# A low-rank weight built in three fp32r passes, with its factors split two phases earlier, in a decoder layer

**Profile.** One profiled execution on the slowest core, in us unless ns is written; L12 is line 12 of the kernel. 1 busy time (PEld: TensorE's weight loads), 2 busy tenths in 40 slices (PEclk: granted clock), 3 DMA queues, 4 the chain that ended last, 5 costly groups with the idle time before them and its releaser, 6 DMA issues. The chain is left out here.

```text
span 3450.9 us, 47117 instructions
## 1 busy us (share of the span) xinstructions
PE 3320.2 (96%) x17332; PEld 2590.7 (75%) x17332; DVE 1470.4 (43%) x2359; ACT 1199.3 (35%) x2414; POOL 1601.9 (46%) x1015
## 2 busy tenths in 40 slices
PE   6999999999999999999999869999999999989999
PEld 5777777777777777877777657777777777763587
DVE  3232242322342223332322336666665666652353
ACT  3223232232332323332222235554554555540110
POOL 3767667576775767754343323333433333320000
PEclk9999999999999999999999989999999999988999
DMA  4333344333434333343232067777677677633141
GB/s 158 118 116 115 118 138 141 116 115 118 137 102 155 116 118 113 128 159 97 73 109 73 31 244 217 221 228 233 197 217 243 208 208 222 204 114 147 37 146 74
DMA packets 165327, 502.54 MB, mean 146 GB/s; under 512 B 20400, under 2 KB 20528, under 8 KB 165176
## 3 DMA queue, kind: packets, MB, share of 16 engines
q1 hardware_dynamic: 162872, 492.06, 45.0%
q10 hardware_dynamic: 2304, 8.39, 0.6%
HBM read 416.48 MB, written 83.89 MB: 145 GB/s over the span
## 5 line engine op out<-in xcount | busy, mean ns | idle before, releaser
L53 PE MATMUL sa_u<-sa_ln_xh,sa_wh 128*128 128x512 f32 x1536 | 628.3, 409 | 4.1 <-DVE sa_ln_xl L258 4.1
L54 PE MATMUL sa_u<-sa_ln_xl,sa_wh 128*128 128x512 f32 x1536 | 599.7, 390 | 0.0
L55 PE MATMUL sa_u<-sa_ln_xh,sa_wl 128*128 128x512 f32 x1536 | 599.3, 390 | 0.0
L455 POOL TENSOR_TENSOR sa_wl<-sa_wraw,sa_wh 128x1024 fp32r<-128x1024 f32 x192 | 460.5, 2403 | 276.3 <-ACT sa_wh L628 276.3
L498 POOL TENSOR_TENSOR sa_pl<-sa_praw,sa_ph 128x1024 fp32r<-128x1024 f32 x128 | 318.3, 2521 | 448.4 <-ACT sa_ph L671 448.4
L1070 POOL TENSOR_TENSOR ca_probs<-ca_probs,ca_inv 128x512 f32<-128x512 f32 x256 | 267.2, 1053 | 555.3 <-DVE ca_inv L1437 555.2
L53 PE MATMUL sa_pr<-sa_ph,sa_oh 128*128 128x512 f32 x1024 | 428.5, 418 | 0.1
L758 DVE TENSOR_TENSOR sa_ol<-sa_o,sa_oh 128x512 fp32r<-128x512 f32 x128 | 88.5, 692 | 741.2 <-ACT sa_oh L683 741.2
L54 PE MATMUL sa_pr<-sa_pl,sa_oh 128*128 128x512 f32 x1024 | 400.5, 391 | 0.0
L55 PE MATMUL sa_pr<-sa_ph,sa_ol 128*128 128x512 f32 x1024 | 400.1, 391 | 0.0
L766 DVE TENSOR_TENSOR sa_acc<-sa_pr,sa_acc 128x512 f32<-128x512 f32 x256 | 176.5, 691 | 508.0 <-PE sa_pr L55 507.7
(11 more groups left out here) (183 smaller groups left out, 5651.7 us busy)
## 6 DMA issues: line engine op xcount, KB each, us to landing
sa_wraw<-in_wqkv SPq DMA_DIRECT2D x192, 512.0 KB, 3.6
sa_praw<-in_wproj SPq DMA_DIRECT2D x128, 512.0 KB, 3.6
ca_wh<-w_folded_hi SPq DMA_DIRECT2D x96, 512.0 KB, 5.1
ca_wl<-w_folded_lo SPq DMA_DIRECT2D x96, 512.0 KB, 6.6
ca_kstack<-k_parts SPq DMA_DIRECT2D x192, 128.0 KB, 3.4
ca_qstack<-q_parts SPq DMA_DIRECT2D x96, 256.0 KB, 5.6
ca_owraw<-in_wo SPq DMA_DIRECT2D x32, 512.0 KB, 3.7
sa_raw<-in_w_turned SPq DMA_DIRECT2D x24, 512.0 KB, 6.3
```

The costliest lines, as they stand in the source:

```text
L53: nc.tensor.matmul(out, ah, bh, start=(first and i == 0), stop=False)
L54: nc.tensor.matmul(out, ah, bl, start=False, stop=False)
L55: ins = nc.tensor.matmul(out, al, bh, start=False, stop=(last and i == len(parts) - 1))
L455: nc.gpsimd.tensor_tensor(wl[:, u % 3], wraw[:, u % 3], f32(wh[:, u % 3]), ALU.subtract).then_inc(w_split, 1)
```

**Starting point.**

| what | value |
|---|---|
| time, median of 3 | 3446.28 us (3443.0 to 3452.0) |
| the profiled execution, its own time | 3452.59 us |
| its span in the trace | 3450.9 us |
| PE busy | 3320.2 us (96%) |
| PEld, DVE, ACT, POOL busy | 2590.7, 1470.4, 1199.3, 1601.9 us |
| mean granted TensorE clock | 0.98 of full speed |
| moved by DMA | 502.54 MB, mean 146 GB/s |

**Task.**

```python
x = x + self_attention(layernorm(x), w_qkv, w_proj)         # 16 x 128 tokens, width 1024
x = x + cross_attention(layernorm(x), ctx, ...)             # q, k, v mixed by `interference`, output + bo
s_head = relu(S_top * alpha + beta)                         # 64 values
W_head = U_top * s_head[None, :] @ Vh_top
W_tail = U_tail * S_tail[None, :] @ Vh_tail                 # rank 960
Bm     = U_tail_r * S_tail_r[None, :]                       # rank 4
delta  = Bm * relu(D)[None, :] @ R @ Vh_tail_r
W_eff  = W_head + W_tail + delta                            # 1024 x 1024
x = x + einsum('bsi,oi->bso', layernorm(x), W_eff) + bias
```

**Modification.** In the last block of self-attention every step now also takes one tile of `uT` and one of `vh` through `raw`: `uT` is scaled by DVE, both are split by ACT and POOL, and both parts are stored to DRAM (`u_hi`, `u_lo`, `v_hi`, `v_lo`). The scale column `s_sb` is prepared in the first phase. The feed-forward phase no longer scales; it loads the parts and multiplies in three passes. The high and low parts of the 4-row `delta` factors are stacked at rows 0, 32 and 64 of 96-row tiles, and one fp32r matmul per piece adds them. `v`'s first 512 columns and `u`'s first three tiles are loaded during cross-attention, into buffers that both phases share; the second 512 columns of `v` are loaded over the first when PE has used them. Storing of `x2` is waited for in the feed-forward phase where its loads need it, no longer at the end of cross-attention. Cross-attention loads the residual tiles 1 to 3 and the next block's tiles one step earlier or later than before, and its first block waits for the context in pairs. In the feed-forward phase the first block's normalisation stands ahead of the splitting of the pieces on DVE and ACT.

```diff
@@ constants_phase @@
+            top = s_sb[0:R_TOP, 0:1]
+
+            nc.vector.tensor_scalar(top, top, ab[:, 0:1], ab[:, 1:2], ALU.mult, ALU.add).then_inc(mix_steps, 1)
+            dve.wait_ge(mix_steps, 8)
+            nc.vector.tensor_scalar(top, top, 0.0, None, ALU.max)
@@ class Step @@
         self.steady = steady
+        self.splits = attn and not steady
@@ self_attention_phase, sync @@
+            def load_factor(s, i):
+                if s.splits:
+                    sp.wait_ge(fold_split, tile_number(s, i))
+                    sp.dma_start(raw[:], tile_of(factors[i], s.attn_g)).then_inc(raw_loaded, 16)
+
+            def store_factor(s, i):
+                if s.splits:
+                    sp.wait_ge(fold_split, tile_number(s, i + 1))
+                    sp.dma_start(tile_of(factors_hi[i], s.attn_g), f32(foldh[:])).then_inc(fold_stored, 16)
+                    sp.dma_start(tile_of(factors_lo[i], s.attn_g), f32(foldl[:])).then_inc(fold_stored, 16)
+
             def step(s):
+                load_factor(s, 0)
                 if s.steady:
                     sp.wait_ge(mix_steps, s.m * MIXES + MIXES)
                     sp.dma_start(raw[:], tile_of(w_turned, s.m)).then_inc(raw_loaded, 16)
@@ -419,8 +448,14 @@
                     sp.wait_ge(ln.turned, s.b * ln.GROUPS + ln.GROUPS)
                     load_x(s.b + 1)
                 if s.nxt:
-                    for u in range(U):
+                    for u in range(3):
                         weights(s.next_g, s.n + 1, u)
+                store_factor(s, 0)
+                load_factor(s, 1)
+                if s.nxt:
+                    for u in range(3, U):
+                        weights(s.next_g, s.n + 1, u)
+                store_factor(s, 1)
@@ self_attention_phase, gpsimd @@
+            def low_factor(s, i):
+                if not s.splits:
+                    return
+                pool.wait_ge(fold_hi, tile_number(s, i + 1))
+                nc.gpsimd.tensor_tensor(foldl[:], raw[:], f32(foldh[:]), ALU.subtract).then_inc(fold_split, 1)
+
             def step(s):
                 if s.attn:
                     for h in range(QPG):
@@ -505,10 +546,13 @@
                     mix_rows(s, 1, [0, 1])
                     weights(s.n, 5)
                     mix_rows(s, 1, [2, 3])
+                low_factor(s, 0)
                 if s.nxt:
                     weights(s.n + 1, 0)
                     fold_low(s)
                     weights(s.n + 1, 1)
+                low_factor(s, 1)
+                if s.nxt:
                     weights(s.n + 1, 2)
@@ self_attention_phase, scalar @@
+                def high_factor(i):
+                    if not s.splits:
+                        return
+                    if i == 0:
+                        act.wait_ge(raw_scaled, m + (1 - FOLDS))
+                    else:
+                        act.wait_ge(raw_loaded, m * 32 + 16 * (i + 1 - FOLDS))
+                    act.wait_ge(fold_stored, m * 64 + 32 * (i + 1 - FOLDS))
+                    nc.scalar.activation(foldh[:], raw[:], ACT.Copy).then_inc(fold_hi, 1)
 ...
                 copy_unit(3)
                 high_o(1)
+                high_factor(0)
                 copy_unit(4)
                 high_fold()
+                high_factor(1)
@@ self_attention_phase, vector @@
+                def scale_factor():
+                    if not s.splits:
+                        return
+                    dve.wait_ge(raw_loaded, m * 32 + 16 * (1 - FOLDS))
+                    column = s_sb[:, s.attn_g:s.attn_g + 1] if isinstance(s.attn_g, int) else s_sb[:, bass.ds(s.attn_g, 1)]
+                    nc.vector.tensor_scalar(raw[:], raw[:], column, None, ALU.mult).then_inc(raw_scaled, 1)
+
                 softmax()
+                scale_factor()
                 low_o(0)
                 next_moments(0)
@@ cross_attention_phase, sync @@
                 after_closing = s.n > CH and s.g == 1
+                if s.attn and s.proj:
+                    next_weights(STEPS[s.m], 2)
                 if after_closing:
                     store_x2(STEPS[s.m], TILES - 1)
-                if s.attn and s.proj:
-                    next_weights(STEPS[s.m], 2)
                 if s.more:
                     load_context(s.b + 1, s.g)
-                    if s.g in (1, 2):
-                        sp.wait_ge(ln.turned, s.b * ln.GROUPS + ln.GROUPS)
-                        load(s.b + 1, ln.x, ln.loaded, [2 * s.g - 2, 2 * s.g - 1])
                 if not s.attn:
                     sp.wait_ge(c_split, KC)
                     load(0, acc, acc_loaded, range(TILES))
 ...
                     if after_closing:
-                        load_acc(s.b, TILES - 1)
+                        load_acc(s.b, 1)
+                        load_acc(s.b, 2)
+                        load_acc(s.b, 3)
 ...
+                if s.more and 1 <= s.g <= TILES:
+                    sp.wait_ge(ln.turned, s.b * ln.GROUPS + ln.GROUPS)
+                    load(s.b + 1, ln.x, ln.loaded, [s.g - 1])
+                if s.b == BLOCKS - 1 and 1 <= s.g <= KC // 2:
+                    for k in (2 * s.g - 2, 2 * s.g - 1):
+                        for half, part in zip(context_halves, (vf_hi, vf_lo)):
+                            sp.dma_start(f32(half[:, k]), part[k, :, 0:HALF]).then_inc(ahead_loaded, 16)
+                if not s.proj:
+                    sp.wait_ge(u_done, s.n * U)
+                    for k in range(U):
+                        sp.dma_start(f32(wh[:, k]), uf_hi[k]).then_inc(ahead_loaded, 16)
+                        sp.dma_start(f32(wl[:, k]), uf_lo[k]).then_inc(ahead_loaded, 16)
                 if s.closing:
                     if s.proj:
                         store_x2(s, 0)
                         store_x2(s, 1)
                         load_acc(s.b, 0)
                         store_x2(s, 2)
-                        load_acc(s.b, 1)
-                        load_acc(s.b, 2)
                     else:
                         for t in range(TILES):
                             store_x2(s, t)
-            for t in range(TILES):
-                sp.wait_ge(x2_stored[t], 16 * BLOCKS)
@@ cross_attention_phase, scalar @@
-                act.wait_ge(c_loaded[k], b * 16 + 16)
-                nc.scalar.activation(ch[:, b % 2, k], raw_context(b, k), ACT.Copy).then_inc(c_hi, 1)
+                act.wait_ge(c_loaded[k // 2], b * 32 + (16 * (k % 2 + 1) if b else 32))
+                nc.scalar.activation(ch[b % 2][:, k], raw_context(b, k), ACT.Copy).then_inc(c_hi, 1)
@@ ffn_phase, gpsimd and sync @@
+            nc.gpsimd.memset(r_cols[:], 0.0).then_inc(cleared, 1)
+            nc.gpsimd.memset(v_rows[:], 0.0).then_inc(cleared, 1)
+
         @block.sync
         def _(sp):
-            sp.dma_start(s_sb[:], s_all).then_inc(small_loaded, 16)
-            sp.dma_start(ab[:, 0:1], alpha).then_inc(small_loaded, 16)
-            sp.dma_start(ab[:, 1:2], beta).then_inc(small_loaded, 16)
             sp.dma_start(small[:, 0:1], s_r).then_inc(small_loaded, 16)
             sp.dma_start(small[:, 1:2], d_r).then_inc(small_loaded, 16)
             sp.dma_start(urT_sb[:], u_rT).then_inc(small_loaded, 16)
-            sp.dma_start(vhr_sb[:], vh_r).then_inc(small_loaded, 16)
-            sp.dma_start(r_sb[:], r_mat).then_inc(small_loaded, 16)
-            for k in range(KC):
-                sp.dma_start(uT_sb[:, k], uT[k]).then_inc(factors_loaded[k // 2], 16)
-                sp.dma_start(vh_sb[:, k], vh[k]).then_inc(factors_loaded[k // 2], 16)
+            sp.wait_ge(cleared, 2)
+            for i in range(3):
+                sp.dma_start(r_cols[:, 32 * i:32 * i + R_INT], r_mat).then_inc(small_loaded, 16)
+                sp.dma_start(v_rows[32 * i:32 * i + R_INT], vh_r).then_inc(small_loaded, 16)
+            for k in range(AHEAD, KC):
+                uh, ul = u_part(k)
+                sp.dma_start(f32(uh), u_hi[k]).then_inc(u_loaded[k - AHEAD], 16)
+                sp.dma_start(f32(ul), u_lo[k]).then_inc(u_loaded[k - AHEAD], 16)
             sp.dma_start(bo_sb[:], bo).then_inc(biases_loaded, 16)
             sp.dma_start(bias_sb[:], bias).then_inc(biases_loaded, 16)
             for t in range(TILES):
+                sp.wait_ge(x2_stored[t], 16 * BLOCKS)
+            for t in range(TILES):
                 sp.dma_start(ln.x[:, t], x2[t]).then_inc(ln.loaded[t], 16)
+            for k in range(KC):
+                sp.wait_ge(v_used, k + 1)
+                sp.dma_start(f32(vh_sb[:, k]), v_hi[k, :, HALF:D]).then_inc(v_loaded[k // 2], 16)
+                sp.dma_start(f32(vl_sb[:, k]), v_lo[k, :, HALF:D]).then_inc(v_loaded[k // 2], 16)
@@ ffn_phase, tensor @@
-            pe.wait_ge(s_steps, 5)
+            def factors(first, k, ws):
+                uh, ul = u_part(k)
+                for w in ws:
+                    cols = slice((w % 2) * HALF, (w % 2 + 1) * HALF)
+                    rows = slice((w // 2) * P, (w // 2 + 1) * P)
+                    if k == 0 and first:
```

(127 more changed lines are left out.)

88 lines of the change are left out of this document (44 added, 44 removed).

**Outcome.** Change in run time: -1.7%.

The changed kernel took 3387.98 us, the median of 4 runs (3385.6 to 3392.27), beside 3445.43 us for the kernel before (4 runs, 3443.0 to 3452.0). The ratio is 0.9832 with a 95% interval of 0.9815 to 0.9849, or 58 us less (52 to 64). It is faster, inside the stated range and 4 us under the stated time of 3392 us.

What follows compares the result with a forecast made beforehand. PE alone was taken to set the feed-forward phase's end, through its weight build. Savings of 32 + 7 + 5 + 2 + 11 = 57 us, against 2 to 3 us of costs, gave 3392 us, between 3376 and 3411.

Steps and rivals of the forecast that it cites:

- Three passes: Weight build: 0.2125 us per pass, 0.64 us per product; 128 products fall from about 115 us to 82, 32 us less.
- Extra rows: Weight build: one full-rate pass each, 9.4 us become about 1.8; 7 us less in first half, some 5 in second.
- DVE's splitting would set the start of the projection: Second half of the build: splitting the pieces on DVE sets the projection's start, so only some 5 us stay.
- the 2 us given to it: Stretch holding the second extra rows: the clock, 0.61 before, should stay full, 2 us more saved.
- Start: Start of the build: early fetching and no wait for stored x2 leave 2 to 4 us plus small product; 11 us less.
- Cost in self-attention and at the start: Added work in last self block and three small loads at the start; with shifted cross-attention loads, 2 to 3 us together.
- The strongest way to slower: Last self block: ScalarE, in order, waits for each second factor, delaying PE's copies; eight 8 us stalls, 64 us, 3455 us.
- some shifted loads in cross-attention: Cross-attention: booked as a cost, within the 2 to 3 us shared with self-attention work and three small loads.

**Why the prediction was right in its sum and wrong in two of its parts.**

The change builds the feed-forward weight in three passes instead of plain fp32, adds the extra rows in one pass of 96 rows instead of four plain rows, fetches the first pieces early, and also reorders loads in cross-attention. It saved 58 us (52 to 64): 3445.43 to 3387.98. The trace, whose two executions lie 60.4 us apart, places 50.6 us of the saving in the weight build and 15.0 us in cross-attention, and takes back 5.2 us elsewhere. So the main cause is the build: from the last product of cross-attention to the first of the projection it was 158.6 us before and is 108.0 us after. By the trace 25 us of that come from the products in three passes, 16 from the extra rows and 10 from the earlier start. The forecast of 3392 us was made of 57 us less for the build and 2 to 3 us more for all else. The build gave 6 us less than that and the other costs were 3 us larger, and 15 us came from cross-attention, where nothing was expected; so the total came out near the forecast by luck, through errors that partly cancel.

- **Three passes: mis-sized.** The forecast took 0.2125 us per pass, from 1882 recorded matmuls in 400 us of self-attention, and so 32 us for 128 products. Of those 1882 only 1606 are such passes; 192 run over only 128 columns, 28 are transposes, and 56 are records of plain matmuls, which are recorded twice. In the weight build 192 passes, timed from start to start, took 43.96 us, 0.229 each. Before, the products took 56.85 + 57.83 = 114.7 us; after, 46 us (3090.3 to 3142.0, less 5.6 for the small product, which prepares the 4-row factor, and the wait ahead of it) + 43.96 = 90. This is 25 us. With the products alone put back to plain fp32 the kernel took about 16 us more; the second half of the build, at full clock in both kernels, was 11.1 us longer (55.07 us for 64 products in place of 43.96). A plain product cost 0.860 us there, and 0.89 to 0.90 in the kernel before, whose clock was 0.51 where the first half begins (3110 to 3120) and 0.59 behind the first four-row products (3180 to 3190); that is the rest. The Trainium skill, page "TensorE: Matmul & The Clock Gate", section "Back-to-back issue gap", gives N / 2.4 + 2.5 ns as the isolated gap from one matmul to the next at the full clock, 216 ns for 512 columns; by that, as an estimate, 128 products would take 83 us. The passes here, each with weights of its own, measured 229 ns, and the measurement decides.
- **Extra rows: right, somewhat low.** Forecast were 7 us in the first half, and 5 and 2 us in the second. The trace has 9.41 to 1.83 us in the first, 7.6 us less, and in the second, from the first extra row to the projection, 17.3 us before and 8.8 after, 8.5 us less. That DVE's splitting would set the start of the projection came true: PE waits there for the pieces that DVE splits, and had 2.26 us of idle time in the 10 us around it. With the four plain rows put back alone the kernel took about 18 us more, and the granted clock fell to 0.50 with PE busy throughout. So the clock was worth more than the 2 us given to it: the first eight four-row products took 11.19 us, where eight plain ones of 128 rows take 6.9 at full clock (8 x 0.860), and the 13 passes behind them took 0.41 us each in place of 0.23.
- **Start: right.** Forecast were 11 us. From the end of cross-attention's last product to the first product of the build it was 16.9 us before; the first gap is 1.5 us now, with 5.6 us for the small product and its wait inside the build: 9.8 us less. With nothing fetched ahead the kernel took about 8 us more, and PE waited 12.8 us in one piece.
- **Cost in self-attention and at the start: right in kind, 4.2 us for 2 to 3.** Self-attention's first output projection is 1.1 us later, its last one 3.1 us, and the first product of cross-attention 4.2 us. The strongest way to slower, a stall of 8 us in each of eight steps, did not come: between those two projections, which span all four blocks, only 2.0 us were added. In six kernels that split the factors in self-attention, cross-attention's first product starts at 2010.7 to 2013.0 us, in two without it at 2006.7 and 2008.8. These six also begin cross-attention with the context awaited in pairs, so the last 1.1 us of the 4.2 need not be the splitting's.
- **Cross-attention: the step that failed.** The forecast booked "some shifted loads in cross-attention" among the costs. They saved time: 15.0 us in the trace. The rows it rested on held no row of the block borders. There SyncE, in order, spent 4.82 us on two residual loads that wait for stores to land, and only then issued the next weights; the three steps at the borders between blocks took 122.7 us before and 104.6 after, and the 28 other steps became 4.1 us longer. The new order of loads and stores alone, in the kernel before, took 11 us off (7 to 16) and brought the borders to 105.7 us; with the old order put back in the changed kernel it took about 10 us more. With only the loads of the next block's tiles put back, cross-attention took 1075.2 us, as long as in the changed kernel (1075.4). By subtraction the gain is that of the x2 store and the residual loads that no longer stand ahead of the weights; no run put these back alone.

What stays open: with the old order put back cross-attention took 1084.4 us, so 9.0 of its 15.0 us returned (at the borders 12 of 18: 116.7 us beside 104.6 and 122.7). The other 6 us were not isolated. The clock may have a part in them: behind PE's wait of 4.0 us at the first border it was 0.50 and 0.77 in two stretches of 4 us in the kernel before, and 0.77 and 0.81 with the old order put back. In the weight build the plain products, the four plain rows and the loads at the start of the phase, each put back alone, made it 18.0, 18.9 and 7.7 us longer, 44.6 of 50.6 us; what the other 6 us are was not isolated either.

**What to carry to other kernels.**

Price a pass from starts along the chain in the stretch where the work will run, never from a count of records, because short matmuls and doubled records make it look cheap. A queue that is issued in order can set the critical path where a wait for a store's landing stands ahead of the next operands, as it did here: look at its issue times at block borders before a change of order is booked as neutral. And a few products with hardly any rows, set between full ones, can cost more than their own time; stacking their parts into one taller pass removed both costs here.

**What the runs showed of the hardware.**

- The granted clock fell although PE was never idle. With 16 four-row fp32 products among the full ones, PE was recorded as busy 10.00 of 10 us and the clock was 0.56 around the first eight (3140 to 3150) and 0.50 around the second (3200 to 3210); with 96-row passes in their place it was 1.00 in both. The Trainium skill, page "TensorE: Matmul & The Clock Gate", section "What's actually happening", says that the gate follows how busy the engine has been; by the busy time of instructions that doesn't hold here, since the recorded busy time was full around the first eight (3140 to 3150) in both kernels and only the rows and the type of these products differed. The type alone doesn't do it: with all 128 full products plain fp32 the clock stayed at 1.00 (3110 to 3120). Whether four rows in fp32r would lower it too was not run.
- A plain fp32 product of 128x128 by 128x512 took 0.860 us at full clock and three fp32r passes 0.687 us.
- Eight four-row products took 11.19 us in a stretch whose clock was 0.56, 1.4 us each: more than a 128-row one at full clock, for 4 of 128 rows.
